# Attention loop: store and x load behind latents and queries, a residual behind the last rotation, a sixth late placement on ScalarE's queue

## The edit

Four edits. SyncE issues two, not three, of the late placements of a half, and ScalarE six, not five. In SyncE's chunk, the store and the x load stand behind the loads of latents and queries. In VectorE's chunk, the residual of the chunk before, tile 0, stands behind the rotation of groups 2 and 3, not ahead of it.

```diff
@@ SyncE, place(c, hf, first)
                     for h in range(4):
                         for x in range(2):
-                            if g == 2 and 2 * h + x > 2:
+                            if g == 2 and 2 * h + x > 1:
                                 continue
@@ SyncE, chunk(c, last)
                 load_keys(c)
                 place(c, 0, False)
-                store(c - 2)
-                load_x(c - 1)
                 load_latents(c, False)
                 if not last:
                     load_queries(c + 1)
+                store(c - 2)
+                load_x(c - 1)
                 place(c, 1, False)
@@ ScalarE, place_last(c, hf)
                 for h in (1, 2, 3):
                     for x in range(2):
-                        if 2 * h + x < 3:
+                        if 2 * h + x < 2:
                             continue
@@ VectorE, chunk(c, first, last)
                 sums(c, 0)
                 rope(c, 1, (1,), False)
                 normalise(c, 0, False)
+                rope(c, 1, (2, 3), False)
                 residual(c - 1, 0, first)
-                rope(c, 1, (2, 3), False)
```

## What the kernel has to compute

```python
def attn(hidden, ...):                       # 128 sequences of 32 tokens, width 512
    q = (rmsnorm(hidden @ w_qa) @ w_qb)      # 32 heads of 128 + 64 features
    q_nope, q_rope = split(q)
    k_c, k_rope = split(hidden @ w_kva)      # 64 latents, 64 rotary features
    q_rope = q_rope * cos + rotate_half(q_rope) * sin
    scores = einsum('bhqd,bhkd->bhqk', concat(q_nope, q_rope), concat(k_nope, k_rope)) * scaling
    out = einsum('bhqk,bhkd->bhqd', softmax(scores), v)
    return out @ w_o
x = x + attn(cond(x, ...), ...)              # this residual is `residual` below
x = x + ffn(cond2(x, ...), ...)
```

## Baseline

| | |
|---|---|
| time, median of 3 runs (lowest to highest) | 1071.1 us (1070.27 to 1072.42) |
| the profiled execution: its own time, its span | 1070.69 us, 1068.9 us |
| mean granted TensorE clock | 0.997 |
| TensorE busy | 1047.5 us (98%) |
| VectorE busy | 701.9 us (66%) |
| ScalarE busy | 416.9 us (39%) |
| GpSimd busy | 249.0 us (23%) |
| placements: issued by SyncE, by ScalarE | 352, 160 |

### One profiled run, no edit

The page is one execution under the profiler, slowest core; times in us unless marked ns, Lnnn a source line. Parts: engine busy times, 40 slices in busy tenths (PEclk is TensorE's granted clock), DMA queues, the critical chain, the costliest instruction groups (busy, mean ns, idle before and its releaser), DMA issues.

```text
span 1068.9 us, 23740 instructions
## 1 busy us (share of the span) xinstructions
PE 1047.5 (98%) x7824; PEld 872.4 (82%) x7824; DVE 701.9 (66%) x1126; ACT 416.9 (39%) x748; POOL 249.0 (23%) x398
## 2 busy tenths in 40 slices
PE   8999989999999999999999999999999999999998
PEld 7888958888888888888888888888888877777876
DVE  5666776767666676767666676766667775545554
ACT  5666642333333333333333333333333233344442
POOL 3333243122221111222211112222111224022220
PEclk9999989999999999999999999999999999999999
DMA  8877342131324323132323313132422245366664
GB/s 315 289 265 269 119 107 74 51 92 50 96 64 110 88 61 91 49 91 54 103 72 91 101 49 91 49 95 61 111 81 71 83 114 154 107 183 181 179 191 132
DMA packets 80185, 123.84 MB, mean 116 GB/s; under 512 B 24093, under 2 KB 39970, under 8 KB 77970
## 3 DMA queue, kind: packets, MB, share of 16 engines
q1 hardware_dynamic: 61810, 94.22, 29.7%
q10 hardware_dynamic: 17792, 28.72, 9.5%
q0 software_dynamic: 544, 0.41, 0.1%
HBM read 64.57 MB, written 25.17 MB: 84 GB/s over the span
## 4 chain that ended last, share of the span: by engine, by line
PE 70%; SPq 11%; POOL 5%; DMA 5%; DVE 4%; issue 4%; ACT 1%; ACTq 0%; POOLq 0%; DVEq 0%
SPq L996 9%; PE o_ps L1149 8%; PE o_ps L1150 8%; PE o_ps L1153 8%; PE s_ps L1118 6%; POOL rot L1380 5%; DMA heads<-rot 3%; PE bank L1102 3%; PE bank L1101 3%; PE bank L1100 3%; PE bank L1099 3%; PE bank L1098 3%; PE s_ps L647 3%; PE s_ps L649 2%; PE s_ps L648 2%
## 5 line engine op out<-in xcount | busy, mean ns | idle before, releaser
L1380 POOL TENSOR_TENSOR rot<-rot_a,rot_b 128x512 f32<-128x512 f32 x96 | 151.6, 1580 | 582.5 <-DVE rot_b L1461 575.7
L1149 PE MATMUL o_ps<-n_hi,c_hi 128*128 128x512 f32 x512 | 204.4, 399 | 0.2 <-ACT c_hi L1317 0.2
L1150 PE MATMUL o_ps<-n_lo,c_hi 128*128 128x512 f32 x512 | 200.3, 391 | 0.0
L1505 DVE TENSOR_TENSOR c_lo<-bank,c_hi 128x1024 fp32r<-128x1024 f32 x64 | 78.4, 1225 | 154.4 <-ACT c_hi L1317 154.4
L1098 PE MATMUL bank<-q_split,w_hi 128*128 128x256 f32 x512 | 145.1, 283 | 0.0
L1100 PE MATMUL bank<-q_split,w_hi 128*128 128x256 f32 x512 | 144.9, 283 | 0.0
L1101 PE MATMUL bank<-q_split,w 128*128 128x256 f32 x512 | 144.9, 283 | 0.0
L1099 PE MATMUL bank<-q_split,w_lo 128*128 128x256 f32 x512 | 144.9, 283 | 0.0
L1102 PE MATMUL bank<-q_split,w 128*128 128x256 f32 x512 | 144.9, 283 | 0.0
L1153 PE MATMUL o_ps<-n_hi,c_lo 128*128 128x512 f32 x512 | 131.3, 389 | 0.0
L1291 ACT ACTIVATE heads<-bank 64x512 f32<-64x512 f32 x128 | 75.8, 592 | 133.6 <-PE bank L1102 125.9
(11 more groups left out here) (176 smaller groups left out, 1805.8 us busy)
## 6 DMA issues: line engine op xcount, KB each, us to landing
heads<-rot SPq DMA_DIRECT2D x352, 64.0 KB, 2.0
heads<-rot ACTq DMA_DIRECT2D x160, 64.0 KB, 2.1
up<-in_up_rows SPq DMA_DIRECT2D x8, 1024.0 KB, 4.9
wo<-in_wo_rows SPq DMA_DIRECT2D x8, 1024.0 KB, 7.5
x_res<-in_x SPq DMA_DIRECT2D x16, 512.0 KB, 4.1
s_x<-x_out SPq DMA_DIRECT2D x16, 512.0 KB, 3.1
out<-heads ACTq DMA_DIRECT2D x32, 256.0 KB, 3.6
x_in<-in_x_cols SPq DMA_DIRECT2D x15, 512.0 KB, 7.4
```

The source lines that it names most:

```text
L1149: pe.matmul(o_ps[:, tl, :], c_hi[:, j, toks], w["n_hi"][:, n, :], start=(n == 0), stop=False)
L1150: pe.matmul(o_ps[:, tl, :], c_hi[:, j, toks], w["n_lo"][:, n, :], start=False, stop=False)
L1380: nc.gpsimd.tensor_tensor(rot[:, :, g, :], rot_a[g % 2][:, :, :], rot_b[g % 2][:, :, :], ALU.add).then_inc(rope_added, 1)
L1505: nc.vector.tensor_tensor(view(c_lo), weighed[:, :, tl, :, :], view(c_hi).bitcast(F32), ALU.subtract).then_inc(c_lo_done, 1)
```

## A guess before measuring

TensorE, busy 98% of the span, was taken as the bound, with only its stalls winnable. 0.33 - 0.25 = +0.08 us a chunk, times 13, about +1 us, partly absorbed: forecast 1071.0 us, range 1068.0 to 1073.3 us.

## On the chip

The edit hardly moved the run time (+0.21%).

| | before | after |
|---|---|---|
| time, median of 20 runs each (lowest to highest) | 1070.82 us (1068.91 to 1073.15) | 1073.29 us (1071.39 to 1076.46) |
| ratio, 95% interval | | 1.0021 (1.0013 to 1.003) |
| profiled execution: its time, its span | 1070.69 us, 1068.9 us | 1074.53 us, 1072.7 us |
| placements issued by SyncE, ScalarE | 352, 160 | 320, 192 |

The kernel became about 2.5 us slower: little, but clear of its noise.

What follows compares the result with a forecast made beforehand.

Steps and rivals of the forecast that it cites:

- no change: Whole kernel: forecast 1071.0 us; chance 0.53 of a time within 0.2%, 0.25 of faster, 0.22 of slower.
- the 0.25 us that half 1 was to win: Half 1: ScalarE's queue ends near 536.19, SyncE's at 535.8, so scores come about 0.25 us earlier.
- the 4.5 us which TensorE waits for placements cap the gain at about 0.4%: Whole run: TensorE idles 4.5 us for the scores' placements, 15 times, capping an earlier placement's gain at about 0.4%.
- ScalarE's queue would end last in half 0 and delay its scores by 0.33 us: Half 0: ScalarE ends at 512.79, later than SyncE's old 512.46, so scores slip about 0.33 us.
- The earlier start of ScalarE's issues: Half 1: the residual leaves the last rotation's path, so ScalarE's issues start about 0.58 us earlier.
- half 0 may absorb part of the sum: Half 0 may absorb part of the +0.08 us a chunk, so the forecast stays 1071.0 us.
- the +1 us of its own sum: Attention loop: +0.08 us a chunk, times 13, makes the kernel about 1 us slower.
- the residual's move would not shorten SyncE's queue: Half 1: SyncE's first eight issues don't wait for the last rotation, so the residual's move alone would not shorten its queue.
- the store's and x load's place gives nothing: Half 0: both are issued after the last placement and needed much later; moving them behind latents and queries gives nothing.

## Review

### Why the prediction was wrong

The forecast was "no change", 1071.0 us; the kernel took 1073.29 us, ratio 1.0021 with an interval (1.0013 to 1.003) that leaves out 1.

Three words are used below. A placement is one of the sixteen DMAs of 64 KB in each half-chunk that move rotated features from `rot` into `heads`. Half 0 and half 1 are the two halves of a chunk. A step is the time from GpSimd's first addition of one half to that of the next, in the median over the loop; it holds the scores of one half.

**The main cause** is the sixth late placement on ScalarE's queue. The scores of a half start about 1.5 us after the issue of the last placement ends, and with six issues ScalarE's queue is the last in both halves. With that placement given back to SyncE, and the moves of the store, x load and residual kept, the kernel took 1068.58 us against 1072.14 us of the kernel before (ratio 0.9958), and a chunk of the loop took 47.32 us, against 47.71 in the changed kernel and 47.55 before. The sixth placement thus costs 0.39 us a chunk, 13 times 5.1 us, and the residual's move wins 0.23, 13 times 3.0 us. What is left of the two is 2.1 us of the 2.5 us that were measured.

**The step that failed** is the 0.25 us that half 1 was to win; the third point has it.

Point by point:

- **That the 4.5 us which TensorE waits for placements cap the gain at about 0.4%: not contradicted.** TensorE is busy 98% of the span, and the fastest of these kernels, the one with the sixth placement given back, won 0.42% (interval 0.27% to 0.57%).
- **That ScalarE's queue would end last in half 0 and delay its scores by 0.33 us: the queue came as forecast, the delay was over-sized.** The last queue ended 7.23 us after SyncE's first issue of the half and not 6.90, exactly 0.33 us later, but the step grew by 0.19 (23.66 to 23.85). Before, TensorE was still finishing the matmuls ahead of the scores when the last placement landed: the scores' first matmul followed without idle time, 1.56 us behind the end of the last issue in the median; in the changed kernel, where TensorE waits, it is 1.44. That part of the slip was free. With the sixth placement moved in half 1 only, half 0 was back at 23.66.
- **That half 1 would win 0.25 us: the step that failed.** It won 0.03 (23.89 to 23.86). The earlier start of ScalarE's issues came as forecast, 3.23 us after SyncE's first issue against 3.84. But the sum priced ScalarE's six issues at 3.72 us, the 3.10 of the five in the old half 1 and 0.62, and they took 4.02, as one of them took 0.87 us and not 0.62. So the queue ended 7.25 us after SyncE's first issue, where 6.98 was forecast, and SyncE's had ended after 7.23 before: nothing was won. Half 0 of the kernel before already showed a dearer rate, five in 3.27 us. The sum was +0.08 us a chunk (0.33 - 0.25) where +0.16 was measured (0.19 - 0.03), and the loop alone lost 2.1 us where about 1 was forecast.
- **That half 0 may absorb part of the sum, so no change: half right, and no help.** Half 0 absorbed 0.14 of its 0.33 us, but half 1 fell short by 0.22. The forecast of 1071.0 us rounded away the +1 us of its own sum.
- **That the residual's move would not shorten SyncE's queue: wrong.** With eleven issues on SyncE and the residual moved, they took 6.90 us in half 1 and not 7.23, and the half fell from 23.89 to 23.67. Before, one of the last issues in each half 1 was long, here the tenth with 0.85 us from start to start beside ScalarE's; with ScalarE half a microsecond earlier none on SyncE took over 0.72. The residual's move is the part that pays, and the sixth placement spent it. It was not run without the move of the store and x load.
- **That the store's and x load's place gives nothing: true alone, wrong in this change.** Moved alone they gave ratio 0.9995 (0.9983 to 1.0007). But when ScalarE's queue ends last, SyncE is free early and would issue the store beside the last placement. With the two put back in the changed kernel, that placement landed after 3.3 us and not 2.0, half 0 took 25.19 us and not 23.85, and the kernel 1089.83 us against 1070.44 before (ratio 1.0176). The sixth placement alone, without this move and the residual's, made 1095.85 us of 1072.14.

The Trainium skill, "DMA: Bandwidth & Descriptors", section "Issuing engines are not separate DMA queues", says that DMAs from different engines end up on the same 16 DMA engines and interleave. The landing of 3.3 us beside the store, against 2.0 without it, agrees. The same section calls the sequencer's time to initiate a DMA usually small beside the DMA itself. Here one issue of 0.6 us stands against a landing of 2.0 us, but the issues of a queue follow one another while the landings overlap: ten or eleven take 6.25 to 7.23 us, and so they weigh more than the landing.

**Outside the loop**, which the prediction did not count, the same placement costs once more. In chunk 0, TensorE waited 2.42 us for the placements of half 0 and not 1.06; in the kernel with the sixth placement in half 1 only it was 1.05. In the profile of the changed kernel the granted clock then fell during these scores, after that wait, to a mean of 0.62 of the 4.5 us around them (mixed of the levels 2.4 and 1.2 GHz), and their matmuls took 634 ns each, not 379, 3.52 us for the 32 and not 1.93:

```profile
140.00:144.50 4.50, 3.61 (x33) 1.74 (x34) 0.03 (x1) 0.03 (x1) 2.50 (x2) 0.62 0.12 34
```

(columns: stretch, its us, busy us of TensorE, its weight loads, VectorE, ScalarE and GpSimd, granted clock, DMA share, GB/s). With the store and x load put back, TensorE waited 2.25 us in chunk 0 and the profile kept the full clock there (379 ns a matmul), so the drop does not come with every run. How much chunk 0 adds to the median stays open: loop 2.1 us and the longer wait 1.4 us sum to 3.5, against 2.5 measured (the interval allows 1.4 to 3.2). Some of it is given back: between the two profiled executions the changed kernel is 3.3 us behind at GpSimd's first addition of the next chunk (the slow matmuls, 1.6 us, are in it), 4.7 us at the end of the loop, and 3.8 us at the end of the span.

### What to carry to other kernels

When many small DMAs gate a step and two queues issue them, write down when each queue ends, from the trace, in every phase of the loop; moving one issue helps only while the receiving queue ends earlier by more than that one issue, and here the margin was 0.3 us against issues of 0.62 us. Price issues by the dearest row that the trace has, and look at what the relieved queue will do next: its next large transfer may start beside the DMA that is now the last. Where a change bundles edits, sum them one by one, as a part that pays (the residual's move, 3 us) can hide behind one that costs (the sixth placement, 5 us).

### What the runs showed of the hardware that was not expected

- A placement of 64 KB from `rot` to `heads` lands in 2.0 us, but in 3.3 us when a store of 512 KB was issued 0.05 to 0.07 us ahead of it on the other queue, and an x load of 512 KB about 0.6 us behind it. The scores waited for it each time: 1.3 us a chunk in the median, and in three chunks seen it took 3.76 to 4.38 us.
- Where both queues issue at once, single issues take 0.72 to 0.88 us and not 0.62: the second of ScalarE's in both halves of the changed kernel (0.79 and 0.87 us in the chunk shown), one of the eighth to tenth of SyncE's in half 1 of the kernel before (0.80 us in the chunk shown). Which one it hits shifts when either queue starts half a microsecond earlier. What causes it was not tested.
- The granted clock fell to its lower level in some of the scores that followed a stall of TensorE, and not in others: after a wait of 2.42 us in chunk 0 of the changed kernel (mean 0.62 over 4.5 us), and after two waits of 2.51 us in the loop of the changed kernel with the store and x load put back (0.50 from 328.70 to 331.20 us), but not after the 2.25 us in chunk 0 of that same profile. Where it fell the 32 score matmuls took 3.23 to 3.52 us and not 1.93.
